# Earlier stores of a matrix pattern, and DMA transposes for fourteen quantised tiles

## The diff under test

The 16 stores of B, which went out one behind each of the last 16 loads, are now issued together behind load 18 (`CHECK + 2`), the third load of the matrix test. The quantised rows of tiles 0 to 13 are turned by DMA transposes that ScalarE issues (SBUF to SBUF, 128x512 f16), in place of TensorE's transposes and ScalarE's copies; tiles 14 and 15 are turned as before. ScalarE issues the transpose of tile m-1 behind the support evacuation of tile m-2. TensorE's support product and VectorE's next write of the same `q16` buffer wait for the transpose to land.

```diff
+    Q_BY_DMA = T - 2
...
-
-                if n >= LOADS - T:
-                    k = n - (LOADS - T)
-                    sp.wait_ge(S("B_made"), k + 1)
-                    sp.dma_start(b_dram[k * P:(k + 1) * P, :], B[:, k, :]).then_inc(S("B_stored"), 16)
+                if n == CHECK + 2:
+                    for k in range(T):
+                        sp.wait_ge(S("B_made"), k + 1)
+                        sp.dma_start(b_dram[k * P:(k + 1) * P, :], B[:, k, :]).then_inc(S("B_stored"), 16)
...
-            def qT_out(m):
-                act.wait_ge(S("qT_psum"), m + 1)
+            def q_turned(m):
+                act.wait_ge(S("q16"), m + 1)
                 if m >= 2:
                     act.wait_ge(S("sup_psum"), m - 1)
+                act.dma_start_transpose(qT[m % 2], q16[m % 2]).then_inc(S(f"q_turned{m % 2}"), 16)
+
+            def qT_out(m):
+                act.wait_ge(S("qT_psum"), m - Q_BY_DMA + 1)
+                act.wait_ge(S("sup_psum"), m - 1)
                 act.activation(qT[m % 2], mem.bank16(4 + m % 2)[:, 0:K4, :], ACT.Copy).then_inc(S("qT_made"), 1)
...
-                if m >= 2:
-                    qT_out(m - 2)
                 if m == T - 1:
                     turned(2, 0)
                 if m >= 2:
                     support(m - 2)
+                if m and m - 1 < Q_BY_DMA:
+                    q_turned(m - 1)
...
                 if m >= 2:
-                    dve.wait_ge(S("qT_psum"), m - 1)
+                    dve.wait_ge(S(f"q_turned{m % 2}"), 16 * (m // 2))
...
                 pe.wait_ge(S("q16"), m + 1)
-                if m >= 2:
-                    pe.wait_ge(S("qT_made"), m - 1)
...
             def support(m):
-                pe.wait_ge(S("qT_made"), m + 1)
+                if m < Q_BY_DMA:
+                    pe.wait_ge(S(f"q_turned{m % 2}"), 16 * (m // 2 + 1))
+                else:
+                    pe.wait_ge(S("qT_made"), m - Q_BY_DMA + 1)
...
                 product(SECOND + m, m, v2, ready, FIRST, "p2_done")
-                if m >= 2:
-                    turn_q(m - 2)
```

## The computation

```python
x = _layernorm(x + _L0_gnn_ref(x, adj, adj))       # adj propagation
x = _layernorm(x + _L1_gnn_ref(x, adj, ...))
# third layer: quantised graph convolution
xq = round(min(x / act_alpha, 1) * 15) / 15 * act_alpha
support = relu(matmul(xq / act_delta, weight_q / wgt_delta) * act_delta * wgt_delta)
out = matmul(adj / adj_scale, act_quant(support) / support_delta) * adj_scale * support_delta
x = _layernorm(x + out)
# fourth layer: attention masked by adj
z = scale * (q @ k.T) * adj
x = _layernorm(x + relu(softmax(where(z == 0, -10000, z)) @ v))
```

## Where the time went without the edit

| what | value |
|---|---|
| median of 3 runs | 371.05 us (370.43 to 373.46) |
| span of the profiled execution, slowest core | 369.1 us |
| spans of the 8 cores | 360.6 to 369.1 us |
| TensorE busy | 349.5 us (95%) |
| VectorE busy | 267.6 us (72%) |
| ScalarE busy | 167.7 us (45%) |
| GpSimd busy | 78.2 us (21%) |
| moved by DMA | 68.55 MB, 186 GB/s mean |
| stores of B, each | 512.0 KB, median 10.3 us from issue to landing |

### One profiled run, no edit

One profiled execution on the slowest core, in us unless ns is written; L12 is line 12 of the kernel. 1 busy time (PEld: TensorE's weight loads), 2 busy tenths in 40 slices (PEclk: granted clock), 3 DMA queues, 4 the chain that ended last, 5 costly groups with the idle time before them and its releaser, 6 DMA issues.

```text
span 369.1 us, 5506 instructions; the slowest of 8 cores (360.6 to 369.1 us)
## 1 busy us (share of the span) xinstructions
PE 349.5 (95%) x2047; PEld 175.1 (47%) x2047; DVE 267.6 (72%) x557; ACT 167.7 (45%) x225; POOL 78.2 (21%) x147
## 2 busy tenths in 40 slices
PE   7789999999999999998889999999999799999894
PEld 6434444444444444443334455554545445775542
DVE  1587766569998758887679899977743868674884
ACT  2575666633232634555445445322453536623431
POOL 6243222210000022000001311134444623000101
PEclk9999999999999999999989999999999999999999
DMA  6999999990036485899997984128857723000001
GB/s 155 334 338 333 349 316 339 324 336 21 2 107 197 122 237 121 243 274 255 248 286 207 308 297 186 57 72 272 229 157 243 190 96 114 3 0 2 0 3 58
DMA packets 21439, 68.55 MB, mean 186 GB/s; under 512 B 2826, under 2 KB 3618, under 8 KB 19108
## 3 DMA queue, kind: packets, MB, share of 16 engines
q1 hardware_dynamic: 17140, 57.71, 50.8%
q0 software_dynamic: 1824, 6.29, 6.0%
q10 hardware_dynamic: 2448, 4.20, 3.1%
HBM read 50.87 MB, written 17.32 MB: 185 GB/s over the span
## 4 chain that ended last, share of the span: by engine, by line
PE 69%; DMA 11%; issue 6%; DVE 6%; ACT 5%; POOL 2%; SPq 1%; ACTq 0%; DVEq 0%; POOLq 0%
PE psum L1544 36%; PE psum L1525 12%; DMA arena<-in_adj 9%; PE psum L1491 4%; PE psum L1669 4%; PE psum L1577 3%; DMA big<-in_W_k 2%; PE psum L1728 1%; PE psum L1740 1%; PE psum L1779 1%; POOL small L595 1%; ACT arena L656 1%; PE psum L1919 1%; ACT arena L654 1%; PE psum L1817 1%
## 5 line engine op out<-in xcount | busy, mean ns | idle before, releaser
L1544 PE MATMUL psum<-big 128*128 128x512 f16 x728 | 163.7, 382 | 0.0
L1544 PEld LDWEIGHTS psum<-big 128*128 128x128 f16 x728 | 70.9, 99 | 83.3 <-issue 2.4
L1525 PE MATMUL psum<-big 128*128 128x512 f16 x196 | 44.7, 379 | 1.0 <-DVE big L865 1.0
L552 POOL TENSOR_SCALAR small<-small 128x1 f32<-128x1 f32 x16 | 7.6, 473 | 117.4 <-DVE small L1000 117.3
L1525 PEld LDWEIGHTS psum<-big 128*128 128x128 f16 x196 | 18.5, 98 | 25.7 <-DVE big L865 4.6
L1669 PE MATMUL psum<-big 128*128 128x512 f16 x128 | 29.3, 379 | 0.0
L865 DVE SCALAR_TENSOR_TENSOR big<-arena,small,big 128x512 f16<-128x512 f32 x16 | 12.0, 752 | 21.3 <-ACT big L641 21.3
L647 ACT ACTIVATE big<-arena,small 128x512 f16<-128x512 f32 x16 | 11.4, 719 | 35.1 <-DVE arena L885 28.3
L687 ACT ACTIVATE arena<-psum,small 128x512 f32<-128x512 f32 x15 | 10.3, 688 | 36.2 <-PE psum L1577 36.2
L654 ACT ACTIVATE arena<-arena,small 128x2048 f32<-128x2048 f32 (+15 forms) x16 | 19.1, 1194 | 10.2 <-DVE arena L952 10.1
L641 ACT ACTIVATE big<-arena,small 128x512 f16<-128x512 f32 x16 | 11.6, 722 | 23.6 <-POOL small L534 23.6
(11 more groups left out here) (302 smaller groups left out, 526.4 us busy)
## 6 DMA issues: line engine op xcount, KB each, us to landing
arena<-in_adj SPq DMA_DIRECT2D x12, 1024.0 KB, 12.2
b_scratch<-big SPq DMA_DIRECT2D x16, 512.0 KB, 10.3
arena<-in_x SPq DMA_DIRECT2D x16, 256.0 KB, 12.5
big<-in_adj SPq DMA_DIRECT2D x4, 1024.0 KB, 12.1
x_scratch<-arena ACTq DMA_DIRECT2D x16, 256.0 KB, 5.4
v_scratch<-big SPq DMA_DIRECT2D x16, 256.0 KB
arena<-in_adj SPq DMA_DIRECT2D x3, 512.0 KB, 7.7
arena<-row_scratch SPq DMA_DIRECT2D x1, 1024.0 KB, 15.3
```

The source lines that it names most:

```text
L1525: last = pe.matmul(psum[:, j, :], B[:, k, j * P:(j + 1) * P], v1[:, k, h, :], start=(k == 0 and h == 0), stop=(k == T - 1 and h == 1), ski ...
L1544: last = pe.matmul(psum[:, bank(s), :], B[:, k, i * P:(i + 1) * P], v[:, k, h, :], start=(k == first and h == 0), stop=(k == T - 1 and h = ...
```

## Measured

The edit cost 1.2% of the run time.

The changed kernel takes 375.62 us (median of 15 runs, 373.61 to 395.01) against 371.05 us before (15 runs, 369.20 to 374.33). The ratio is 1.012 (95% interval 1.009 to 1.015): the kernel is slower by 1.2%, about 4.5 us. Runs in which one die was slowed, here two of the 15, are left out of every ratio.

What follows compares the result with a forecast made beforehand. TensorE was taken to bound the second product, except from 153 to 187 us, where it idled. Gains of 3.5, 1 and 3.1 us sum to 7.6; 371 - 7.6 + 1 gives about 364.5 us, range 359.5 to 377.

Steps and rivals of the forecast that it cites:

- the sum: Idle time, clock and transposes expected back in the second product: 7.6 us, before 1 us taken off for single late DMA transposes.
- a hole of the DMA engines: Behind load 18, from 80 to 98 us, the DMA share is 0.18; the moved stores, 8.4 MB, were to fall there.
- Idle time of TensorE in the second product: From 153 to 187 us TensorE is busy 29.38 of 34.00 us; of 4.6 us idle, 3.5 expected back.
- Clock: In the 17 us behind 187 us TensorE's granted clock is 0.91, costing 1.5 us; 1 us expected back.
- TensorE's transposes: In the second product, TensorE's transposes take 0.22 us a tile, times 14: 3.1 us of certain work saved.
- DMA transposes in 6.4 us of slack: Each, issued at 158.1 us, must land before the support product at 164.5; mostly enough, 1 us lost to single late ones.
- The price they were measured by: Stores of x, twice the bytes of a DMA transpose, land in 5.4 us among the same traffic, against 6.4 us available.
- The rival of the forecast: Second product: transposes land in about 7.5 us, 1.1 late on 14 tiles, 15 us; kernel 379 us; slower by over 1%: 0.19.

## Looking back

### Why the prediction was wrong

The kernel became 4.5 us slower, where 6.5 us faster had been forecast. The main cause has two parts, neither of which was in the sum: the stores, moved early, held up a load and with it TensorE (7.1 us on the median core), and TensorE's last branch came to wait for its code (3.9 us). Together they outweigh a gain of 6.7 us that came nearly as forecast. Each part taken away alone gave back over 4 us of the kernel's time.

The first part is the end. With 56 transposes and 14 waits fewer, TensorE's program is some 8 KB shorter (an estimate: 126 of its 4177 instruction records are gone, and 17 fetches of 16 KB bring in the whole), and the 16 KB piece of code that its last branch needs is no longer fetched 16 us ahead but only behind the branch, which then takes 3.6 to 4.5 us in place of 0.39. The forecast counted the transposes that TensorE no longer makes as 3.1 us of certain gain and put nothing on the program that they leave shorter. With the program filled up again to its old length, and all else as changed, the kernel took 371.4 us in place of 375.6. With the program of the kernel before made 8 KB longer by matmuls whose result nothing reads, that kernel too lost 1.2%, 3.0 us of it in the branch of the slowest core. The Trainium skill's page "Runtime: NRT & Kernel Launch", section "Instruction fetch mechanics", says that code is fetched ahead in sequence in blocks of 16 KiB and that a taken branch to a block outside the window has to wait for a DMA fetch of it. The trace agrees: 16 KB a fetch, one 1 us behind the branch, 4 us of waiting.

The second part is the backlog of the stores. The forecast put them into a hole of the DMA engines (busy 0.18 from 80 to 98 us) at no cost, and counted only what their absence gives back later. That step failed: it never asked when the next load was due and when the last store would land. The 8.4 MB kept the engines full (share 1.03 from 91 to 103 us, 1.04 from 103 to 108.4), four of the 16 stores were still out when the next load of the matrix test was issued at 103.1 us, and it landed in 10.9 us in place of 5.6. VectorE stood 6.0 us, and through the program orders of VectorE and ScalarE this reached TensorE as 4.75 us of idle time and 6 us at the lower of its two clocks (0.51 granted, 1.2 of 2.4 GHz). The first support product, near the start of the second product, came 7.1 us later on the median core. With 8 of the 16 stores early the load landed in 5.6 us, the stall and the clock loss were gone, and the kernel took 371.1 us. With all 16 moved and nothing else changed the stall was there too, and the kernel lost about 5 us.

Point by point:

- Idle time of TensorE in the second product, 3.5 us of 4.6 expected back: right. From 153 to 187 us it was then busy 34.00 of 34.00 us. The 4.6 us were those of the slowest core; the 8 cores idled 0.0 to 4.6 us in the whole second product (median 3.4), and after the change none of them did.
- Clock, 1 of 1.5 us back: right there (0.91 became 1.00), though only the slowest core had this loss. A loss twice that size arose at 139 us, on every core, with the new gap.
- TensorE's transposes, 3.1 us: right. The stretch from first to last support product took 115.5 us with only the stores moved and TensorE turning all tiles, and 112.6 with the DMA transposes, 2.9 less.
- Together the second product gained 6.7 us on the median core, against the 7.6 of the sum less 1 for late transposes.
- DMA transposes in 6.4 us of slack, 1 us lost: right for this kernel (median 4.0 us to landing, no wait), but only since the stores were gone from that stretch. With the stores put back and the DMA transposes kept, they took up to 13.3 us, and the kernel 379.6. The price they were measured by was misread: 5.4 us is the median over all 16 stores of x, of which half go out when the engines are calmer. In the busy stretch, from 143 to 205 us, the profile before has them at nearly twice that:

```profile
x_scratch<-arena ACTq DMA_DIRECT2D x7, 256.0 KB, 10.3
```

In the changed kernel they took 5.7 us there. So the term came out by the early stores and not by the comparison it was taken from.

- The Trainium skill's "Advanced Engine Details and Errata", section "X-Bar Transpose (TRN2)", has transposing DMAs as fast as ordinary ones; here 128 KB needed 4.0 us where stores of 256 KB on the same queue needed 4.7, so per byte, from issue to landing, they were slower; what of that is a fixed cost and what is rate the trace doesn't part.
- The rival of the forecast, transposes that land 1.1 us late on each tile at 379 us, was not what happened. With the transposes by DMA and the stores left late the kernel came near its time (379.6 us), mostly by a few very late transposes (up to 9.0 us of waiting for one).

The sum with the two missing terms is -6.7 + 7.1 + 3.9 = +4.3 us on the median core. The third product took 1.4 us more there, so the median core lost about 6 us in all, more than the 4.5 us measured on the slowest: the slowest core before was the one with the most idle time in the second product, and had the most to gain. The third product took 1.4 us more too in the kernel before with only the useless matmuls added, and its time differs by 3 us between the cores of one execution, so it isn't laid to the change; what sets it was not followed.

What stays open: half the stores with the filled-up program took 369.9 us, 0.6% faster than before but 2.9 us over the 367 that two additive causes give. On the median core the two do add up: with the program filled up alone it took 3.7 us less than the changed kernel's 370.7, with half of the stores early alone 5.1 less, and with both 9.9 less. In the profiled execution its slowest core waited 7.0 us for one transpose that landed after 13.7; why that one was so late was not tried.

### What to carry to other kernels

A hole in the DMA engines is as long as the time to the next load that something waits for. Count the bytes moved into it, with those already queued, against the rate of the profile, and move only what lands before (here 12 of the 16 stores had landed by then; 8 early ones, which were tried, left the load alone). A change that lengthens or shortens one engine's program also moves its code against the pieces that are fetched: compare the time from the last useful instruction to the end of the span, before and after, and fill the program up to its old length before judging the change. A transfer put on a path that had none is paid at its worst landing on the slowest of 8 cores, not at its median, and its price is to be read from the stretch where it will run.

### What the hardware showed

- TensorE's last branch took 2.8 to 4.5 us where its code was fetched only behind it, against 0.39 to 0.49 with it fetched ahead; the fetch itself is one packet of 16 KB, 0.9 to 2.1 us.
- DMA transposes of 128x512 f16 from SBUF to SBUF are cut small. ScalarE's queue (q10) went from 2448 to 10064 packets for 14 of them, 7616 / 14 = 544 each, and from 4.20 to 6.03 MB, so about 240 bytes a packet.
- They also hold ScalarE's queue longer: issuing one took 1.2 to 2.1 us over the runs, a plain store 0.33 to 0.37. The timeline after has both, and behind the transpose 0.63 us of idle time put down to issue:

```profile
161.54 0.33 ACTq L716 DMA_DIRECT2D x_scratch<-arena  x1
...
165.20 1.21 ACTq L676 DMA_TRANSPOSE big<-arena  x1
...
166.45 1.47 ACT L654 ACTIVATE arena<-arena,small 128x1408 f32<-128x1408 f32 x1 [0.63 <-issue]
```

- The granted clock fell to its lower level with gaps of TensorE: in the changed kernel at 138.1 us, 2.4 us into a gap of 3.6 that stood 0.6 us behind one of 1.2, and for 6.8 us. With the stores put back and the DMA transposes kept it fell at 170.8 us, 4.4 us into a gap of 6.5 (mean 0.90 over 153 to 187 us). In the kernel before it fell at 186.8 us, 1.3 us behind a gap of 2.4, and for 3.4 us.
